# Self-attention in a four-layer megakernel: queries and row maxima summed on TensorE, copied out by ScalarE

## What was changed

- In `project_heads`, from the third group on, two spins stand before each group of row scores, in the banks that the group is about to write (6 groups, so 12 spins a stage).
- `self_attention` begins with two spins, and keeps the spin before every third score tile in unit 0 alone.
- `minus_max` is 16-bit. One matmul against a 16-bit identity puts the unit's queries into the ring bank, and four 16-bit matmuls add the turned maxima there (`join_maxima`), in place of four 32-bit transposes.
- ScalarE copies the bank to `q_stack` (`take_joined`), before the unit's first exponential for unit 0 and before the eleventh tile's exponential for the next unit. VectorE's addition is gone.
- In the last quarter of a unit VectorE normalises the unit before ahead of that quarter's first maxima, where it came after them.

```diff
@@ project_heads, tensor
                                 pe.wait_ge(max_ready, g - 1)
+                            if g >= 2:
+                                for k in range(2):
+                                    spin(core, 1, row_banks(g)[:, k, :])
                             row_scores(core, 0, g, row_banks(g)).then_inc(rows_ready, 1)
@@ self_attention, tensor
+            def join_maxima(u):
+                b, c = u // NC, u % NC
+                bank = ring_bank(place_of_turn(u))
+                nc.tensor.matmul(bank, core.ident_half, core.q_stack[:, c, b * S:(b + 1) * S], start=True, stop=False)
+                for i in range(NTB):
+                    last = nc.tensor.matmul(bank[:, i * P:(i + 1) * P], core.minus_max[:, u % 2, i, :], core.ident_half,
+                                            start=False, stop=(i == NTB - 1))
+                last.then_inc(max_turned, 1)
+
             def turn_maxima(u):
                 pe.wait_ge(max_ready, GROUPS * u)
                 emptied(place_of_turn(u))
-                for i in range(NTB):
-                    last = nc.tensor.transpose(ring_bank(place_of_turn(u))[:, i * P:(i + 1) * P], core.minus_max[:, u % 2, i, :],
-                                               ident)
-                last.then_inc(max_turned, 1)
+                join_maxima(u)
...
-                if k % 3 == 1:
+                if u == 0 and k % 3 == 1:
                     spin(core, 1, ring_bank(place_of_tile(n)))
...
+            spin(core, 2, ring_bank(0))
             maxima(1, 0)
             maxima(1, 1)
-            for i in range(NTB):
-                last = nc.tensor.transpose(ring_bank(0)[:, i * P:(i + 1) * P], core.minus_max[:, 0, i, :], ident)
-            last.then_inc(max_turned, 1)
+            join_maxima(0)
@@ self_attention, scalar
+            def take_joined(u):
+                b, c = u // NC, u % NC
+                act.wait_ge(max_turned, u + 1)
+                nc.scalar.activation(core.q_stack[:, c, b * S:(b + 1) * S], ring_bank(place_of_turn(u)),
+                                     ACT.Copy).then_inc(max_added, 1)
+
             warm(core, ACT.Exp)
+            take_joined(0)
             for u in range(UNITS):
                 for k in range(TILES):
+                    if k == 10 and u + 1 < UNITS:
+                        take_joined(u + 1)
@@ self_attention, vector
-            def add_maxima(u):
-                b, c = u // NC, u % NC
-                dve.wait_ge(max_turned, u + 1)
-                q = core.q_stack[:, c, b * S:(b + 1) * S]
-                nc.vector.tensor_tensor(q, q, ring_bank(place_of_turn(u)), ALU.add).then_inc(max_added, 1)
-
             maxima(1, 0)
-            add_maxima(0)
             maxima(1, 1)
...
                     groups = early(u, quarter)
+                    if quarter == 3 and u >= 1:
+                        normalise(u - 1)
                     if groups:
                         maxima(*groups[0])
-                    if quarter == 3 and u + 1 < UNITS:
-                        add_maxima(u + 1)
-                    if quarter == 3 and u >= 1:
-                        normalise(u - 1)
                     if len(groups) == 2:
                         maxima(*groups[1])
@@ allot, first_loads
-    core.minus_max = core.sbuf("minus_max", [P, 2, NTB, P])[:, :, :, :]
+    core.minus_max = core.sbuf("minus_max", [P, 2, NTB, P], F16)[:, :, :, :]
+    core.ident_half = core.sbuf("ident_half", [P, P], F16)[:, :]
...
+            link(nc.vector.tensor_copy(core.ident_half, core.consts["ident"]))
```

## The program it belongs to

```python
# first layer, dense path: H = 16, hd = 8, s = 512
scores = jnp.einsum('bqhd,bkhd->bhqk', q, k) / np.sqrt(hd).astype(np.float32)
causal = jnp.tril(jnp.ones((s, s), bool))
scores = jnp.where(causal, scores, jnp.finfo(scores.dtype).min)
attn = jax.nn.softmax(scores, axis=-1)
o = jnp.einsum('bhqk,bkhd->bqhd', attn, v).reshape(b, s, d)
...
# third layer, each of N_LAYERS = 4 inner layers
h = rmsnorm(x, n1[l])
qkv = h @ Wqkv[l].T + bqkv[l]
q, k, v = jnp.split(qkv, 3, axis=-1)
q = apply_rope(split_heads(q, H), cos, sin)
k = apply_rope(split_heads(k, H), cos, sin)
v = split_heads(v, H)
o = merge_heads(sdpa(q, k, v, causal_bias)) @ Wo[l].T + bo[l]
```

## Where the time went without the edit

| | |
|---|---|
| time, median of 3 runs | 1605.22 us (1603.49 to 1607.79) |
| the profiled execution's own time | 1605.26 us |
| its span in the profile | 1603.4 us |
| mean granted TensorE clock, share of full speed | 0.957 |
| TensorE matmul busy | 1404.6 us (88%) |
| VectorE busy | 960.6 us (60%) |
| ScalarE busy | 717.7 us (45%) |

### Profiler output for the unedited kernel

How to read it: one execution, slowest core, us unless ns; L and a number is a source line. 1 busy time by engine, 2 the same in 40 slices (tenths; PEclk the granted TensorE clock), 3 DMA queues, 4 the chain that set the end, 5 groups by cost and what they waited for, 6 DMA issues and landing times. The chain is left out here.

```text
span 1603.4 us, 28222 instructions
## 1 busy us (share of the span) xinstructions
PE 1404.6 (88%) x11139; PEld 844.6 (53%) x11141; DVE 960.6 (60%) x2415; ACT 717.7 (45%) x1484; POOL 156.9 (10%) x216
## 2 busy tenths in 40 slices
PE   5799898899889878997889887998869899997998
PEld 4444454556444544445444454445425577775676
DVE  4567465654677646756467555766554477776333
ACT  2456423232466435654266444664333466664221
POOL 1212100200012100222012110222000000000000
PEclk9989999999989998999989999899989899999999
DMA  3100001010000000000000000000010200000000
GB/s 113 65 10 2 1 1 68 30 42 1 1 21 2 1 19 21 2 1 19 1 21 2 1 18 2 21 2 0 19 54 1 107 1 1 1 1 1 1 1 14
DMA packets 5593, 27.74 MB, mean 17 GB/s; under 512 B 672, under 2 KB 3040, under 8 KB 4704
## 3 DMA queue, kind: packets, MB, share of 16 engines
q1 hardware_dynamic: 5472, 25.98, 4.4%
HBM read 25.46 MB, written 0.52 MB: 16 GB/s over the span
## 5 line engine op out<-in xcount | busy, mean ns | idle before, releaser
L652 DVE TENSOR_REDUCE minus_max<-ps 128x2 f32<-128x1024 f32 (+2 forms) x320 | 255.7, 822 | 92.7 <-PE ps L642 86.1
L980 ACT ACTIVATE scratch<-ps 128x512 f32<-128x512 f32 (+1 forms) x480 | 228.9, 531 | 159.4 <-PE ps L888 158.7
L163 PE MATMUL ps<-pick 128*128 128x512 f16 x556 | 174.9, 405 | 40.0 <-issue 14.9
L962 POOL TENSOR_SCALAR_AFFINE_SELECT scratch<-scratch 128x512 f32<-128x512 f32 x160 | 100.0, 637 | 678.4 <-ACT scratch L980 678.3
L1135 PEld LDWEIGHTS ps<-weights,hidden 128*128 128x128 f32 x1216 | 143.6, 192 | 26.7 <-issue 23.5
L888 PE MATMUL ps<-stacks 32*128 32x512 f16 (+3 forms) x640 | 146.9, 320 | 3.9 <-DVE stacks L1010 3.9
L902 PE MATMUL ps<-scratch,stacks 128*32 128x256 f32 (+2 forms) x1600 | 126.3, 397 | 22.9 <-DVE hidden L996 22.9
L1135 PE MATMUL ps<-weights,hidden 128*128 128x128 f32 x1216 | 144.2, 275 | 2.2 <-DVE hidden L1188 2.2
L1188 DVE TENSOR_TENSOR hidden<-hidden,ps 128x512 f32<-128x512 f32 x88 | 60.4, 688 | 99.0 <-ACT hidden L1168 98.5
L163 PEld LDWEIGHTS ps<-pick 128*128 128x128 f16 x556 | 51.0, 101 | 122.8 <-issue 63.0
L1168 ACT ACTIVATE hidden<-ps 128x512 f32<-128x512 f32 x88 | 52.6, 598 | 139.2 <-PE ps L1114 139.2
(11 more groups left out here) (284 smaller groups left out, 2320.2 us busy)
## 6 DMA issues: line engine op xcount, KB each, us to landing
weights<-in_l3f SPq DMA_DIRECT2D x1, 4184.0 KB, 12.5
weights<-in_l2a SPq DMA_DIRECT2D x5, 707.5 KB, 4.7
weights<-in_l1f SPq DMA_DIRECT2D x1, 3076.0 KB, 10.2
weights<-in_l2b SPq DMA_DIRECT2D x4, 768.5 KB, 4.3
weights<-in_l0f SPq DMA_DIRECT2D x1, 2756.0 KB, 9.7
weights<-in_l3x SPq DMA_DIRECT2D x1, 2126.0 KB, 8.1
weights<-in_l0x SPq DMA_DIRECT2D x1, 2114.0 KB, 10.7
weights<-in_l2f SPq DMA_DIRECT2D x1, 1616.5 KB, 6.7
```

The costliest lines, as they stand in the source:

```text
L163: core.nc.tensor.matmul(core.ps[:, SPIN_BANK, :] if bank is None else bank, left, right, start=True, stop=True)
L652: return core.nc.vector.tensor_reduce(core.minus_max[:, u % 2, i, first:first + HROWS + 1:HROWS], banks[:, :, 0:(i + 1) * P], AX.X, ALU.ma ...
L962: nc.gpsimd.affine_select(diagonal, diagonal, pattern=[[0, HPC], [1, P]], compare_op=ALU.is_ge, fill=0.0, base=0, channel_multiplier=-1).t ...
L980: nc.scalar.activation(core.head_probs[:, (u % 2) * HPC + k % HPC, at:at + w], ring_bank(place_of_tile(n))[:, 0:w], ACT.Exp, scale=float(H ...
```

## Timing with the edit

New time over old: 0.9865, so faster.

The changed kernel takes 1584.99 us (median of 4 runs, 1579.94 to 1586.43) against 1605.93 us before (median of 4): a ratio of 0.9865, 95% interval 0.9838 to 0.9892, 21 us faster. The forecast was 1569 us, 36 us faster, with a range of 1546 to 1594.

What follows compares the result with a forecast made beforehand. TensorE was taken to bound the steady unit (8.85 of 9.60 us busy). Units -42, projection spins +12.5, clock -7.5 and ScalarE's copy wait +1 sum to -36 us: 1569 us, range 1546 to 1594.

Steps and rivals of the forecast that it cites:

- The unit's length: Steady self-attention unit, bound by TensorE: from 9.59 us to 8.4 us, 1.2 us less, 42 us over 35 units.
- gave 0.6 us back: Steady unit: TensorE alone would need some 7.8 us, but three engines over 80% busy mesh imperfectly, so 8.4 us.
- Removing four spins a unit: TensorE's path in steady self-attention units: four spins go, at 0.21 us of stream each, 0.85 us.
- Removing the 0.75 us wait for the normalised output: TensorE's gap before the next value product: normalising first removes most of 0.75 us.
- Sixteen-bit joining: Unit's queries and maxima: 16-bit matmuls of about 0.42 us replace 0.66 us of transposes, saving 0.2 us or more.
- The cost of the new spins in the projection: Head projection, TensorE almost without a gap: 12 spins at 0.21 us add 2.5 us a stage, 12.5 us over five.
- The 1 us put in for ScalarE's first copy waiting behind its table load: ScalarE's first copy: a few tenths of waiting behind its table load, entered as +1 in the sum.
- The clock, forecast as 7.5 us gained by holding it into unit 0: Unit 0, before partly at 1.2 of 2.4 GHz: spins hold the clock, gaining 1.5 us a stage, 7.5 us in all.
- The way to the other side that the forecast named: Steady units without spins lose the clock; half at 11 us gives about 1625 us; chance of slower 0.15.

## Looking back

### Why the prediction was right in its direction and too high in its gain

**The main cause.** The change is faster because a steady unit of self-attention falls from 9.59 to 7.88 us at full TensorE clock. Measured between the starts of the first and the last unit of the five stages, the 30 units behind the units 0 would save 51 us by it, and the units 0 save 3 us. Of that the clock takes back 34 us: after the 14 spins that the change adds to each stage it stays at 1.2 GHz through unit 1 and often unit 2, which costs 35.8 us, against 2.1 us before. In the rest of the program the same 14 spins make the five head projections about 14 us longer (2.75 us measured in one), which the shorter ends of the stages nearly make up. Without those spins the changed kernel takes 1557.75 us; with them alone the kernel before takes 1645.15 us against 1605.74 us beside it. Their harm is shown from both sides.

That the time lies within the range is in part luck, as two large misses offset each other. The unit came out 0.5 us shorter than forecast, some 18 us over 35 units. The clock, put at 7.5 us gained, cost 31 us net (34 us more lost behind the units 0, 3 us gained in them), 38 us the other way.

**The unit's length, forecast 8.4 us, measured 7.88.** The mechanism was right, and a term was mis-sized: the forecast took 1.8 us off TensorE's path and then gave 0.6 us back, for three busy engines and a ring of three banks that would not mesh. Hardly anything was given back: TensorE is busy 7.75 of 7.88 us, so 0.13 us is left idle, and VectorE with 6.68 us and ScalarE with 6.54 us, its new copy among them, fit into the unit.
- Removing four spins a unit, put at 0.85 us: 0.86 us measured, by putting them back (8.74 us).
- Removing the 0.75 us wait for the normalised output: right in size, wrong in source. With the normalising back in its old place the unit takes 7.94 us and the product does not wait, and with the spins back in every unit TensorE has no gap either. By elimination it is the addition taken from VectorE that counts, 0.69 us that stood ahead of the normalising and waited for the turned maxima; putting the addition back alone was not tried.
- Sixteen-bit joining, put at 0.2 us less than four 32-bit transposes: hardly a gain. The forecast took the transposes' duration (0.66 us), but they overlap the spin behind them, which began 0.49 us after they did. The joining holds TensorE for 0.54 us where a score tile follows, and for 0.45 us where the same spin follows, with the spins back in every unit: 0.04 us less, like for like.

**The cost of the new spins in the projection, forecast 2.5 us a stage: 2.75 us measured.** The price was right, 0.21 us from a spin's start to the next matmul's. The forecast counted the 12 spins in the projection and left out the two behind it; taking out all 14 made the stretch 2.94 us shorter, 0.21 us each. The 1 us put in for ScalarE's first copy waiting behind its table load did not come: in the second stage the copy starts 0.03 us after the joining's last matmul ends.

**The clock, forecast as 7.5 us gained by holding it into unit 0.** This step failed. Unit 0 did gain: five units 0 take 42.0 us in place of 45.0, 3 us. But the clock fell all the same, 0.5 to 5 us after unit 0's copy (ScalarE's copy of its joined queries) in place of about its start, and in four of five stages it came back later: unit 1 ran whole at 0.50 (13.35 us), where before the change the clock rose early in unit 1 in all five stages. Around the falls TensorE had gaps (unit 0 of the second stage has it busy 7.06 of 8.45 us), and in the low unit 1 it had none. The forecast counted what the spins would buy and did not ask what the clock does once they end.

**The way to the other side that the forecast named**, steady units without spins losing the clock, half of them at 11 us: it is not so. A unit that has the full clock keeps it without spins, to the end of all five stages (7.88 us each, granted clock 1.00). But low units did come, in units 1 to 3, and there spins in the unit help only in part: with spins in every unit 24.7 us were lost in place of 35.8, and unit 1 still took 12.5 to 15.1 us in four stages.

The Trainium skill, in "TensorE: Matmul & The Clock Gate", section "What's actually happening", says that "the default state is throttled, and activity releases the throttle". This trace agrees with the two levels that the section gives, 1.2 and 2.4 GHz. But it does not show that work alone brings the clock back at once: TensorE worked without a gap for 13.36 us at 0.50, and for 26 us in the last stage, before it rose. Where the two differ, the measurement decides.

**What stays open.** Why the clock stays low so much longer behind the new spins is not settled. The later fall alone does not explain it: in the first stage unit 0 kept the clock longest (0.80 over its 8.05 us), and there unit 1 took only 9.72 us. Nor was it tried which of the 14 spins do it, the 12 in the projection or the 2 at the start of self-attention. The changed kernel without them still loses 15 us, against 2 us before the change, so the new units have a part of their own in the loss; with the spins in unit 1 restored as well, the units of 11 to 13 us are gone in the profiled execution, but the median is only 2.4 us lower.

### What to carry to other kernels

Judge filler matmuls by the whole stretch behind them: look at the granted clock unit by unit after they end, not only where they stand, and try the change without them before keeping them. Where one engine's wait ends on another engine's queue, what counts is the work that stands ahead in that queue: taking a 0.69 us addition out of VectorE's queue, with the sum made on TensorE and copied by an engine with room, took away a 0.75 us wait, and reordering alone was worth 0.06 us. Size a matmul by the distance to the next start, not by its duration.

### What the runs showed of the hardware that was not expected

- TensorE can be 100% busy for 13.36 us, and for 26 us over two units, at a granted clock of 0.50, and the same instructions hold 1.00 for five units once they have it (7.88 us each). Work that kept the clock did not win it back at once.
- Spins that kept the clock at 1.00 a few microseconds longer cost 39 us in a kernel of 1606 us; some 14 us of it are their own stream. How long a low stretch lasts also differs between stages of one execution that hold the same instructions: unit 1 took 15.18 us in the second and fourth stage with those spins, and 10.62 us in the third.
